# A recurrence with a mixture of experts beside it: another pace for the first group's pieces, and inner rows turned by transposes

## The diff under test

Four things change. From the second piece on, a piece of group 0 begins no less than four steps after the piece before it (three for the other groups). A tile is turned no less than five steps, instead of three, after its fetch is placed, up to step 512. A result placed before step 512 is combined three steps after its gather instead of two. The inner rows, in f32, are turned by `transpose` instead of by a product with the f32 identity, and the plan counts 0.34 instead of 0.64 for it.

```diff
+PACE = (4, 3, 3, 3)
...
-                self.flip[three], used, three = i, used + 0.64, three + 1
+                self.flip[three], used, three = i, used + 0.34, three + 1
...
-            elif one < n_pieces and one == two and (one < 1 or self.second[one - 1] < i):
+            elif one < n_pieces and one == two and (one < 1 or self.second[one - 1] < i) and (
+                    one < 1 or i > S or i >= self.first[one - 1] + PACE[self.pieces[one][0]]):
...
-                if i >= self.ready[self.pieces[p][0]] + 3 and (turned < 2 or (old is not None and old < i)) and one >= p - 2:
+                sent = max(self.ready[self.pieces[p][0]], 0 if turned < 2 else self.turn[turned - 2] + 1)
+                if i >= sent + (5 if i <= S else 3) and (turned < 2 or (old is not None and old < i)) and one >= p - 2:
...
-        self.finish = [[at + 2 for at in row] for row in self.gather]
+        self.finish = [[at + (3 if at < S else 2) for at in row] for row in self.gather]
...
-                    mm = pe.matmul(ps[:, bank_of_flip(j), hc * P:(hc + 1) * P], hidf[:, hc * P:(hc + 1) * P], identf[:], start=(hc == 0),
-                                   stop=(hc == HC - 1), skip_group_check=True)
+                    mm = pe.transpose(ps[:, bank_of_flip(j), hc * P:(hc + 1) * P], hidf[:, hc * P:(hc + 1) * P], identf[:])
```

## What the kernel has to compute

```python
x = x + attention(interpolate(x, cond))          # not touched by the change
h = cond                                         # (4, 512)
for t in range(512):                             # the recurrence (GRU), batch of 4
    gi, gh = x[:, t] @ W_ih + b_ih, h @ W_hh + b_hh
    r, z = sigmoid(gi_r + gh_r), sigmoid(gi_z + gh_z)
    n = tanh(gi_n + r * gh_n)
    h = (1 - z) * n + z * h
    states[:, t] = h
# feed-forward on all 2048 states: a shared layer and the 2 best of 16 experts
score = sigmoid(states @ gate.T);  top 2, weights normalised
out = x + shared(states) + sum over the two experts e of weight_e * expert_e(states)
# shared and expert_e: (silu(s @ w1.T) * (s @ w3.T)) @ w2.T, inner width 704 and 352
```

## Where the time went without the edit

| what | value |
|---|---|
| time, median of 3 (lowest to highest) | 2453.12 us (2450.98 to 2455.35) |
| profiled execution: time, span | 2462.6 us, 2460.7 us |
| TensorE matmul busy | 2066.2 us (84%) |
| VectorE busy | 1717.0 us (70%) |
| ScalarE busy | 956.1 us (39%) |
| GpSimd busy | 536.5 us (22%) |
| TensorE busy in 1020 to 1100 us (recurrence alone) | 42.48 of 80 us |
| TensorE busy in 1340 to 1420 us (with pieces of group 0) | 79.17 of 80 us |

### Its profile

The page is one execution under the profiler, slowest core; times in us unless marked ns, Lnnn a source line. Parts: engine busy times, 40 slices in busy tenths (PEclk is TensorE's granted clock), DMA queues, the critical chain, the costliest instruction groups (busy, mean ns, idle before and its releaser), DMA issues.

```text
span 2460.7 us, 127028 instructions
## 1 busy us (share of the span) xinstructions
PE 2066.2 (84%) x55683; PEld 1426.4 (58%) x55900; DVE 1717.0 (70%) x6182; ACT 956.1 (39%) x3041; POOL 536.5 (22%) x1297
## 2 busy tenths in 40 slices
PE   7788898787999997459799994578999998999895
PEld 3334343435777776446677764456667766767563
DVE  5747484834777767678788888678778888878432
ACT  5374737172333332223344442223344443444342
POOL 2405030102111111111211423112112423114202
PEclk9899999898999999999999999989999999999998
DMA  4101000006011110200355553000445544445695
GB/s 172 60 3 36 3 19 3 2 3 221 20 34 38 43 43 27 101 4 4 105 175 169 170 172 92 5 21 29 126 163 177 173 139 129 152 168 172 210 313 182
DMA packets 109353, 238.36 MB, mean 97 GB/s; under 512 B 13952, under 2 KB 32896, under 8 KB 108672
## 3 DMA queue, kind: packets, MB, share of 16 engines
q1 hardware_dynamic: 96960, 182.25, 21.9%
q0 software_dynamic: 11840, 47.98, 6.2%
HBM read 170.93 MB, written 59.24 MB: 94 GB/s over the span
## 4 chain that ended last, share of the span: by engine, by line
PE 41%; DVE 23%; issue 6%; ACT 3%; POOL 1%; DMA 1%; DVEq 0%; POOLq 0%; SPq 0%; ACTq 0%
PE ps L1579 12%; PE ps L1612 11%; PE ps L1585 10%; DVE turn L1415 5%; PE ps L1653 4%; DVE ur L1418 3%; PE ps L1632 3%; DVE hst L1437 3%; ACT z L1311 3%; DVE turn L1420 2%; DVE hst L1440 2%; DVE parts_h L1432 2%; DVE uz L1426 2%; PE ps L1672 2%; DVE hnew L1438 1%
## 5 line engine op out<-in xcount | busy, mean ns | idle before, releaser
L1585 PE MATMUL ps<-whh,hst 128*8 128x128 f16 x32768 | 571.4, 221 | 14.8 <-issue 14.5
L1585 PEld LDWEIGHTS ps<-whh,hst 128*8 128x8 f16 x32768 | 514.3, 89 | 39.7 <-issue 19.1
L1579 PE MATMUL ps<-whh,hst 128*8 128x256 f16 x8192 | 317.5, 276 | 234.5 <-DVE hst L1440 226.5
L1309 ACT ACTIVATE keep_r<-ur 128x16 f32<-128x16 f32 x512 | 118.3, 231 | 864.9 <-DVE ur L1418 864.9
L1210 POOL COPY hb<-hst 128x32 f16<-128x32 f16 x512 | 174.0, 340 | 1269.9 <-DVE hst L1440 1268.1
L1415 DVE STREAM_TRANSPOSE turn<-ps 128x256 f32<-128x256 f32 x512 | 230.8, 451 | 224.4 <-PE ps L1579 222.0
L1579 PEld LDWEIGHTS ps<-whh,hst 128*8 128x8 f16 x8192 | 155.6, 86 | 399.6 <-DVE hst L1440 370.5
L1612 PE MATMUL ps<-bulk,xT 128*128 128x352 bf16 x1472 | 250.8, 316 | 1.8 <-ACT xT L1334 1.2
L529 DVE TENSOR_REDUCE mx<-ps 128x2 f32<-128x256 f32 (+3 forms) x256 | 196.4, 818 | 33.9 <-PE ps L717 33.5
L434 ACT ACTIVATE stage<-ps,cs 128x1024 f32<-128x1024 f32 (+3 forms) x256 | 186.5, 790 | 72.2 <-PE ps L740 63.7
L1311 ACT ACTIVATE z<-uz 128x16 f32<-128x16 f32 x512 | 110.6, 216 | 196.7 <-DVE uz L1426 196.7
(11 more groups left out here) (196 smaller groups left out, 3060.9 us busy)
## 6 DMA issues: line engine op xcount, KB each, us to landing
bulk<-in_experts SPq DMA_DIRECT2D x144, 352.0 KB, 5.1
bulk<-in_experts SPq DMA_DIRECT2D x72, 384.0 KB, 4.3
taken<-rows_in SPq DMA_DIRECT2D x92, 256.0 KB
rows_out<-yt SPq DMA_DIRECT2D x92, 256.0 KB, 2.6
rows_in<-taken SPq DMA_DIRECT2D x50, 256.0 KB, 3.4
gi_scratch<-bulk SPq DMA_DIRECT2D x72, 128.0 KB, 1.7
spare<-gi_scratch SPq DMA_DIRECT2D x36, 128.0 KB, 2.8
gi<-gi_scratch SPq DMA_DIRECT2D x36, 128.0 KB
```

The costliest lines, as they stand in the source:

```text
L1579: mm = pe.matmul(ps[j * COLS:j * COLS + 2 * B, bank, 0:2 * P], state, whh[:, :, k, at:at + P], start=(k == 0), stop=(k == KT - 1), skip_gr ...
L1585: mm = pe.matmul(ps[j * COLS:j * COLS + 2 * B, bank, 0:P], state, whh[:, s, k, at:at + P], start=(k + s == 0), stop=(k == KT - 1 and s == ...
```

## A guess before measuring

The prediction took TensorE, without a gap in loaded steps, to bound the recurrence and the part after it; gains of 10, 3, 6 and 9 us summed to 28, taken as 26, giving 2427 us, range 2406 to 2446.

## Measured

The edit hardly moved the run time (-0.44%).

The changed kernel takes 2442.62 us (median of 7, 2438.96 to 2448.51) against 2453.12 us for the kernel before (2450.98 to 2455.35): a ratio of 0.9956 with an interval of 0.9945 to 0.9967, or 10.5 us less. That is faster, and less than half of the 26 us forecast.

The account below looks back on a forecast made before the run.

Parts of the forecast that it names:

- the four terms that were added up: Whole kernel: 10 us from group 0's pace, 3 from the clock, 6 from later turns in the scan, 9 after it.
- After the recurrence: After the scan TensorE is full at 4.88 us a piece; some 27 pieces gain 0.35 us each, 9 us.
- the step that failed: Loaded recurrence steps: TensorE has no gap, 3.3 us against a chain of 3.1; group 0's pieces cost about 0.6 us each.
- the 6 us counted for some 60 later turns: In the scan, about 60 later pieces gain 0.1 us each by the transpose, as their step falls to the chain.
- The pace: Group 0, a piece every fourth step: about 0.3 us won per piece, 10 us in all for 35 pieces.
- The clock: The shorter quiet stretch before step 320 may remove the stretch at a granted clock of 0.70: 3 us, an estimate.
- The later turn and the later combination: Tiles' turns and results' combinations: hardly matter, since tiles already go up six steps after the tile two before; nothing counted.
- The way to the other side: ScalarE's copies delay its sigmoid 0.4 us in 25 steps, transpose costs as product: 2462 us; slower by over 0.2%: 0.07.

## Looking back

### Why the prediction was wrong

**The main cause of the gain, and its size.** The kernel took 2442.62 us, inside the range of 2406 to 2446, but 10.5 us less than before and not the 26 forecast; three of the four terms that were added up came out too large. Of the measured 10.5 us, about 7 to 8 come from the transposes after the recurrence and about 4 from the slower pace of group 0. With the transposes alone the time was 0.9967 of that before, with only the 30 transposes behind the recurrence 0.9971, and with the pace alone 0.9984. The whole change had 0.9956.

**After the recurrence: right.** The prediction said TensorE is full there and that 27 pieces gain 0.35 us each, 9 us. TensorE does run without gaps, a piece went from 4.89 to 4.54 us, and the part behind the last step from about 189 us (188.2 to 189.8 in three profiles with the product) to about 181 (180.2 to 182.1 in three with transposes). The size was right within 1 to 2 us, though for 30 turns and not 27, so that each won a little less than 0.34.

**Inside the recurrence: the step that failed.** The prediction read a full TensorE as the bound. It took 3.33 us a loaded step against 3.11 us a step with no feed-forward work, saw no gap on TensorE in the loaded one, and laid all of the difference, 0.6 us a piece, to TensorE. A full engine can be one whose work only just fits. In the regular loaded steps of the kernel before a step took 3.17 us, and 3.13 with nothing beside it: TensorE overran the chain through VectorE and ScalarE by 0.04 us a step, 0.1 us a piece and not 0.6. The loaded step from which the prediction read its 3.3 us wasn't a regular one: GpSimd was issuing an indirect load beside it, and its 64 small products took 1.20 us, where they take 1.07 elsewhere. In the 40 us of the 3.33 us, 9 of the 12 steps had such a load. These are lines of that step in the kernel before:

```profile
1388.11 1.20 PE L1585 MATMUL ps<-whh,hst 128*8 128x128 f16 x64
1388.36 0.97 POOL L1241 DMA_INDIRECT bulk<-in_experts,owners  x1 [0.40 <-issue]
```

In the regular loaded step of the changed kernel, when the transpose took 0.4 us off a step, 0.04 us reached the step and 0.28 us became a wait for the state. So the 6 us counted for some 60 later turns weren't there. With 94 turns inside the recurrence put back to products, the time was the same (2449.34 and 2449.91 us); by the lengths of the steps up to 3.25 us, they gave about 1 us: what those steps take above 3.13 fell to 4.2 us in all, from 5.2 to 5.5.

The direct test is the kernel with half of the layers' products left out inside the recurrence, 1.2 us of TensorE's work for each of about 95 pieces, some 113 us in all. It got only 20 us shorter. In the same loaded 40 us TensorE was busy 35.96 us instead of 39.58, and both had 12 steps. Full rows did cost something, in the heavy steps: about 10 of the 20 us came from 32 steps that were over 3.5 us in all four profiles with the old pace and full products, and the steps up to 3.25 us gave 2 to 3. The Trainium skill, Perfetto Trace Analysis, Identifying Performance Opportunities, says that TensorE's matmul busy share is not a good measure of how close it is to roofline. Here it didn't tell what set the time either: 39.58 and 35.96 us busy went with the same 12 steps.

**Where the rest of the excess is.** Over steps 160 to 511 the kernels with the old pace and full layers spend 76 to 81 us more than 3.13 us a step, and nearly all of it is in irregular steps. About 25 us lie in some 120 steps of 3.25 to 3.5 us. Half of these are steps in which GpSimd loads the weights of a group's last tiles by an index; among the last tiles of group 0 the median step is 3.30 us with TensorE full and 3.27 with the layers halved. The larger part, 45 to 50 us, lies in 54 to 59 steps of over 3.5 us. Of those, 32 are long in all four profiles, with 24 to 27 us in all: many are at a group's start. Most of the others have a halt in TensorE's instruction stream in them or in the step beside them (18 to 21 of 20 to 24 in the four profiles), as in this timeline of the kernel before:

```profile
1301.16 0.61 PE L1579 MATMUL ps<-whh,hst 128*8 128x256 f16 x16
1301.60 0.67 PE L1585 MATMUL ps<-whh,hst 128*8 128x128 f16 x35
1303.06 0.61 PE L1585 MATMUL ps<-whh,hst 128*8 128x128 f16 x29 [0.79 <-issue]
```

The 64 products of one gate stop after 35 and go on 0.8 us later, with no semaphore behind it that the profile shows. Taking half of the layers' products out of the steps left 11.2 us of such halts, of 11 to 15. Cutting the weight transfers to a quarter left 1.0 us, and of the 20 to 24 long steps that come and go 3 were left. So the halts hang on the weight transfers; one execution shows it, and by what way a transfer holds up the instruction stream isn't settled.

**The pace: right in direction, too large.** Forecast were 10 us for the steps themselves and 3 for the clock. With the pace of four steps for group 0 alone, 3.9 us were measured (0.9984, interval 0.9973 to 0.9994). In the profiles steps 160 to 320 went from about 529 us to 524 or 525. The steps of over 3.5 us among them became fewer (19 to 21 down to 10 or 12, without those at the low clock in the kernel before, worth 5 to 8 us), and the short ones lost their 0.04 us (1 us). But four us came back: 77 steps instead of about 49 lie at 3.25 to 3.5 us. One reason was foreseen: a tile's turn and all three down products now share a step. In the changed kernel's timeline:

```profile
1214.09 1.47 PE L1655 MATMUL ps<-bulk,hid 128*128 128x512 bf16 x6
1215.40 0.61 PE L1674 MATMUL ps<-identh,taken 128*128 128x128 f16 x8
1215.94 0.61 PE L1582 MATMUL ps<-whh,hst 128*8 128x256 f16 x16
```

TensorE has no gap, and the step takes 3.29 us, 0.15 more than the chain needs; 24 steps are of this kind. The prediction had put this at 0.3. The other reason was missed: the tiles with indirect loads now take four steps each, and all four are long, where three were.

**The clock: a mechanism without the weight given to it.** The prediction counted 3 us for a stretch at a clock of 0.70 just before step 320. In that profile it cost about 7 us: the granted clock fell to 0.50, its lower level (1.2 GHz), for 23 us, and six steps took 3.85 to 4.37 us, after 43 us at 1.00 in which TensorE was busy for 20.5. With the same quiet, two other profiles had 1.00 in those 40 us and two had 0.91. Filling the quiet with matmuls changed the time by a ratio of 1.0010 (0.9996 to 1.0024). So it comes in some executions only, and one profile's stretch was taken for a steady cost.

**The later turn and the later combination: nothing against it.** Nothing was counted for them, nor for the smaller count of a turn in the plan. Pace and transposes multiplied give 0.9951 against 0.9956 for all, so nothing that shows is left; no run had them alone, and with intervals of 0.001 each a few us could hide.

**The way to the other side: half of it.** The prediction's rival was that ScalarE's copies of a result and of a tile, now in one step, hold up its sigmoid by 0.4 us, while the transpose costs as much as the product. The copies do follow each other, here after the step shown above:

```profile
1217.41 0.23 ACT L1312 ACTIVATE keep_r<-ur 128x16 f32<-128x16 f32 x1 [2.29 <-DVE ur L1421]
...
1219.14 0.58 ACT L1345 COPY base<-ps 128x512 f32<-128x512 f32 x1
1219.61 1.03 ACT L1337 COPY xT<-ps 128x1024 f16<-128x1024 f16 x1
1220.55 0.23 ACT L1312 ACTIVATE keep_r<-ur 128x16 f32<-128x16 f32 x1
```

The sigmoid comes 3.14 us after the one before it, so it isn't held up. Before the tiles with indirect loads there are 13 such steps, and 11 of them take 3.13 or 3.14 us. And the transpose costs about half of the product.

### What to carry to other kernels

An engine without a gap beside a chain of fixed length need not be the bound. Take the loaded step from more than one place, and look at what other engines do in it. Compare a regular loaded step with an empty one, by the median and not by the mean over a stretch, and ask by how much the work overruns the chain: only that can be won. Work taken off the same engine pays in full where nothing else paces it, here behind the recurrence. And before a stretch at a low clock is counted, look for it in a second execution.

### What the runs showed of the hardware

- A 128x128 block in f32 turned by a product with the identity leaves two records, by a transpose one. Three blocks took 0.67 us as products from their start to the next work (2348.99 to 2349.66), and 0.32 us as transposes (2337.05 to 2337.37), about half. The Trainium skill, TensorE: Matmul & The Clock Gate, Terms, calls the transpose mode four times faster for FP32; the spacing measured here gives a factor of 2.1.
- In steps in which GpSimd issues an indirect load, the 64 small recurrent products take some 1.2 us (1.18 to 1.24) instead of 1.07, and the step is about 0.15 us longer, with TensorE idle or not. No run took the load out of such a step.
- The 64 products of a step can halt in the middle with no semaphore behind it that the profile shows, up to 1.9 us. From step 160 on the kernel before has 17 such halts, 11.5 us in all. With half of the layers' products left out there were 12, with 11.2 us; with a quarter of the weights transferred 2, with 1.0 us.
- The mean granted clock over the same 40 us, with the same quiet stretch in the program, was 0.70 in one profile, 0.91 in two and 1.00 in two.
